# A merged counting loop and the first aggregation of a graph network: order of the one-hots, place of the bounds, waits per block

**Trace summary.** The page is one execution under the profiler, slowest core; times in us unless marked ns, Lnnn a source line. Parts: engine busy times, 40 slices in busy tenths (PEclk is TensorE's granted clock), DMA queues, the critical chain, the costliest instruction groups (busy, mean ns, idle before and its releaser), DMA issues.

```text
span 2958.1 us, 52403 instructions
## 1 busy us (share of the span) xinstructions
PE 2565.2 (87%) x14479; PEld 2416.0 (82%) x14513; DVE 1549.8 (52%) x2724; ACT 1133.6 (38%) x1977; POOL 833.3 (28%) x1090
## 2 busy tenths in 40 slices
PE   0666779859999999999999999678878889988799
PEld 0244579859999999999999999657778789978799
DVE  7754443463344434433444343488754687687634
ACT  3111242223444444444444444365532246446421
POOL 1677300004555555555555555100000000000000
PEclk9998889989999999999999999899989999989899
DMA  4100011144555555555555554687730200011102
GB/s 166 54 1 1 0 40 38 48 159 165 176 176 187 191 186 177 177 178 172 179 186 191 186 176 144 210 299 252 237 120 33 85 28 10 11 43 54 54 11 95
DMA packets 116745, 361.99 MB, mean 122 GB/s; under 512 B 22254, under 2 KB 22722, under 8 KB 116642
## 3 DMA queue, kind: packets, MB, share of 16 engines
q1 hardware_dynamic: 78241, 224.33, 22.0%
q0 software_dynamic: 38464, 137.17, 13.4%
HBM read 271.90 MB, written 93.37 MB: 123 GB/s over the span
## 4 chain that ended last, share of the span: by engine, by line
PE 77%; DVE 9%; issue 6%; ACT 3%; DMA 3%; DVEq 2%; ACTq 0%; SPq 0%; POOL 0%; POOLq 0%
PE ps L1352 51%; PE ps L1407 12%; PE ps L1343 5%; PE ps L1466 4%; PE ps L1541 3%; DMA land<-messages 1%; DVE h_act L999 1%; ACT land L750 1%; DVE w_a L924 1%; DVE land L1053 1%; DVEq L1184 1%; DMA land<-in_L_gnn_W 1%; ACT agg_w L760 1%; DVE land L1012 0%; DVE xw L1310 0%
## 5 line engine op out<-in xcount | busy, mean ns | idle before, releaser
L1352 PE MATMUL ps<-w_a,h_t 128*128 128x384 f32 x5580 | 1022.1, 339 | 1.9 <-DVE h_t L930 1.5
L1352 PEld LDWEIGHTS ps<-w_a,h_t 128*128 128x128 f32 x5580 | 971.5, 190 | 6.5 <-DVE h_t L930 3.9
L1407 PE MATMUL ps<-xw,agg_w 128*128 128x384 f32 x2800 | 528.6, 351 | 86.4 <-DVE agg_w L1024 55.3
L1407 PEld LDWEIGHTS ps<-xw,agg_w 128*128 128x128 f32 x2800 | 516.6, 198 | 95.3 <-issue 85.4
L1352 PE MATMUL ps<-xw,h_t 128*128 128x384 f32 x3132 | 577.3, 341 | 0.0
L1257 DVE TENSOR_TENSOR h_t<-ps,h_t 128x256 fp32r<-128x256 f32 x516 | 218.4, 423 | 678.4 <-ACT h_t L858 475.0
L1352 PEld LDWEIGHTS ps<-xw,h_t 128*128 128x128 f32 x3132 | 548.9, 188 | 0.0
L858 ACT ACTIVATE h_t<-ps 128x256 fp32r<-128x256 f32 x516 | 198.2, 384 | 669.5 <-PE ps L1352 443.3
L659 POOL DMA_INDIRECT messages<-land,rec_stage x172 | 199.6, 1161 | 353.0 <-ACT land L852 349.6
L1343 PE MATMUL ps<-ident,land 128*128 128x128 f32 x1398 | 196.8, 278 | 91.8 <-DVE land L937 33.3
L1343 PEld LDWEIGHTS ps<-ident,land 128*128 128x128 f32 x1398 | 168.8, 143 | 105.3 <-issue 44.8
(11 more groups left out here) (212 smaller groups left out, 2034.0 us busy)
## 6 DMA issues: line engine op xcount, KB each, us to landing
land<-in_L_gnn_W_rel SPq DMA_DIRECT2D x68, 1152.0 KB
land<-messages SPq DMA_DIRECT2D x92, 768.0 KB, 5.7
land<-x_state SPq DMA_DIRECT2D x40, 384.0 KB, 3.1
land<-in_L_gnn_W SPq DMA_DIRECT2D x10, 1152.0 KB
x_state<-land SPq DMA_DIRECT2D x30, 384.0 KB, 2.3
adj<-x_state SPq DMA_DIRECT2D x10, 384.0 KB, 3.0
h_act<-x_state SPq DMA_DIRECT2D x1, 3840.0 KB
h_table<-h_act SPq DMA_DIRECT2D x10, 384.0 KB, 2.3
```

The source lines that it names most:

```text
L1352: ins = pe.matmul(acc(h), h_t[:, a, k, :], w[:, b, k, h * HF:(h + 1) * HF], start=(k == 0 and a == 0 and b == 0), stop=(stop and k == KB - ...
L1407: ins = pe.matmul(ps[:, 2 + 2 * u + h, 0:wide], agg_w[:, a, b, :], xw[:, c, b, h * HF:h * HF + wide], start=first, stop=last, skip_group_c ...
```

**Old kernel.**

| | us |
|---|---|
| median of 3 runs | 2950.74 |
| the profiled execution's own time | 2960.18 |
| its span | 2958.1 |
| TensorE busy | 2565.2 (87%) |
| VectorE busy | 1549.8 (52%) |
| ScalarE busy | 1133.6 (38%) |
| the 519 recorded L1466 matmuls, busy | 122.9 |
| idle of TensorE just before L1466 | 74.8 |
| idle of TensorE just before L1407, all six aggregations | 86.4 |

**Computes.**

```python
h = x @ W
deg = segment_sum(ones, dst)              # self-loops included
dinv = where(deg > 0, rsqrt(deg), 0.0)
out = segment_sum(h[src] * dinv[src] * dinv[dst], dst) + b
cnt = segment_sum(ones, edge_type * n + dst)   # for the second layer
```

**Change tried.** VectorE's loop: in a quad the source one-hots 0 and 1 are written ahead of the destination and type ones, each when its own buffer is free; one increment of `C.hot` now stands for both, so a quad has three increments and TensorE's waits are renumbered. The quads of tile 0 are taken out ahead of the loop, and the loop turns from tile 1: a turn begins with the copy, the inverse and the low halves of the tile before, with the three loads between the inverse and the low halves, and ends with the quads. The last tile's part stands behind the loop. TensorE loads its bounds at the head of a tile, ahead of the waits and the zeroing. At the seam the two conversions of tile 0's counts are made ahead of the scaled tiles, and TensorE's products of `L0a` wait for the scaled tiles one by one.

```diff
             def agg_gcn(n):          # ScalarE
...
-                high(0, False)
+                if n != "L0a":
+                    high(0, False)
...
             act.activation(small[:, 7, 0:NT], deg[:], ACT.Sqrt).then_inc(C.root, 1)
+            first_counts_high()
             act.wait_ge(C.dinv, 1)
...
             def agg_gcn(n):          # VectorE
-                low(0)
-                if n == STAGES[0]:
-                    dve.sem_inc(g.ofree, 2)
+                if n != STAGES[0]:
+                    low(0)
...
                     j = column(c0, q, q0, 0, ECP - QUAD)
-                    dve.wait_ge(C.mm, q * QUAD + 1)
-                    source(0)
+                    for k in range(2):
+                        dve.wait_ge(C.mm, q * QUAD + (k + 1))
+                        source(k)
                     dve.wait_ge(C.mm, q * QUAD + QUAD)
...
-                    for k in range(1, QUAD):
+                    for k in range(2, QUAD):
                         source(k).then_inc(C.hot, 1)
...
+            one_hots(0, *quads(dve, 0))
+            with dve.Fori(1, NT) as t:
+                first_copy(t - 1)
+                inverse(t - 1)
+                tile_quads = quads(dve, t)
+                first_low(t - 1)
+                one_hots(t, *tile_quads)
+            first_copy(NT - 1)
+            inverse(NT - 1)
+            first_low(NT - 1)
...
             dve.sem_inc(F.ofree, 2)
+            dve.sem_inc(G["L0a"].ofree, 2)
+            counts_low(G["L0a"], 0)
             with dve.Fori(0, NT) as t:
                 dve.wait_ge(F.ohigh, t + 1)
...
                         def block_products(b, parts):      # TensorE
+                            if n == "L0a":
+                                pe.wait_ge(T[n].ofree, b + 3)
...
             def count_tile(t, first):
+                q0, q1 = bounds(pe, ctl_quad, t, QMAX)
                 pe.wait_ge(C.evac, t)
                 pe.wait_ge(C.inv, t)
...
-                q0, q1 = bounds(pe, ctl_quad, t, QMAX)
                 with pe.Fori(q0, q1) as q:
                     for k in range(QUAD):
-                        pe.wait_ge(C.hot, q * QUAD + (k + 1))
+                        pe.wait_ge(C.hot, q * (QUAD - 1) + max(k, 1))
```

More of the change, by code:

```diff
@@ L721, in root_and_relu, with counts_high, first_counts_high @@
                 act.activation(tile_rows(h_act, t), tile_rows(h_act, t), ACT.Relu).then_inc(s.act, 1)
+            def counts_high(g, t, busy):
+                for k in range(2):
+                    if busy:
+                        act.wait_ge(g.mm, 2 * t + (2 * g.first + k - 1))
+                    act.activation(agg_w[:, 0, BH * k:BH * (k + 1), :], adj[:, BH * k:BH * (k + 1), ds(t * P, P)], ACT.Copy)\
+                       .then_inc(g.high, 1)
+            def first_counts_high():
+                counts_high(G["L0a"], 0, False)
             def agg_gcn(n):
@@ L726, in high @@
                 def high(t, busy):
[L727 to L731, removed]
-                high(0, False)
+                    counts_high(g, t, busy)
+                if n != "L0a":
+                    high(0, False)
                 def one(t, u, more, _):
@@ L1015, in finish, with counts_low @@
                     normalize(g, t, xtile, 3 * t + 1 if n in S else 2 * t)
+            def counts_low(g, t):
+                for k in range(2):
+                    dve.wait_ge(g.high, 2 * t + (2 * g.first + k + 1))
+                    b = slice(BH * k, BH * (k + 1))
+                    dve.tensor_tensor(agg_w[:, 1, b, :], adj[:, b, ds(t * P, P)], agg_f[:, 0, b, :], ALU.subtract)\
+                       .then_inc(g.low, 1)
             def agg_gcn(n):
@@ L1020, in low @@
                 def low(t):
[L1021 to L1025, removed]
-                low(0)
-                if n == STAGES[0]:
-                    dve.sem_inc(g.ofree, 2)
+                    counts_low(g, t)
+                if n != STAGES[0]:
+                    low(0)
                 dve.wait_ge(bias_land, 16 * (BIAS_ORDER.index(n) + 1))
@@ L1178, in _, with first_copy, inverse, first_low @@
             F = T["L0a"]
-            with dve.Fori(0, NT) as t:
-                q0, q1, c0 = quads(dve, t)
+            def first_copy(t):
+                dve.wait_ge(LN.act, t + 1)
+                dve.wait_ge(F.turned, KG * t)
+                dve.tensor_copy(rows[:, 2, :], tile_rows(h_act, t)).then_inc(F.copied, 1)
+            def inverse(t):
+                dve.wait_ge(C.evac, t + 1)
+                inv = tile_rows(inv_cnt, t)
+                dve.tensor_scalar(inv, ps_flat[:, NP:NP + NR], 1.0, None, ALU.max).then_inc(C.chain, 1)
+                dve.wait_ge(C.chain, t + 1)
+                dve.sem_inc(turn_taken, 1)
+                dve.reciprocal(inv, inv).then_inc(C.inv, 1)
+            def first_low(t):
+                for g in range(KG):
+                    dve.wait_ge(F.high, KG * t + (g + 1))
+                    dve.tensor_tensor(h_t[:, 1, 2 * g:2 * g + 2, :], first_group(g), h_t[:, 0, 2 * g:2 * g + 2, :].bitcast(F32),
+                                      ALU.subtract).then_inc(F.low, 1)
+            def one_hots(t, q0, q1, c0):
                 with dve.Fori(q0, q1) as q:
```

**Forecast.** TensorE bounds the kernel, waiting on VectorE's one-hots in the counting loop, with VectorE's loads setting tile heads. Terms -8.4 + 1.7 + 0.5 - 7 - 6.7 + 0.5 = -19.4 us from the 2950.74 us median: 2931 us, range 2917 to 2949.

**After the run.** Change in run time: -1.1%.

The changed kernel takes 2917.3 us (median of 4 runs, 2916.8 to 2918.5), the one before 2952.05 us on the same chip (4 runs, 2941.2 to 2956.5). The ratio is 0.9888, with 95% between 0.9861 and 0.9916: 34.8 us faster. I had said 2931 us with 2917 to 2949. The sign is right and the time lies in the range, but only 0.3 us inside its lower end, and outside the forecast's own 2924 to 2937: the gain is nearly twice the 19.4 us forecast. The span went from 2958.1 to 2914.8 us and the mean granted clock from 0.955 to 0.965.

What follows compares the result with a forecast made beforehand.

Steps and rivals of the forecast that it cites:

- The heads: Heads of tiles 2 to 9 in the counting loop: quads start 1.05 us earlier each, -8.4 us in all.
- The clock: Slow quads after tile heads: shorter idle keeps TensorE's clock up in some tiles, -7 us, bounds 0 and -17.8.
- the clock never falls: Rival for quads after heads: the whole 17.8 us of slow-clock excess goes, -30.2 us in all, 2920.5 us; chance 0.14.
- Tile 1: Tile 1's head: loads exposed before tile 0's low halves delay its first quad, +1.7 us, bounds 0.5 to 2.7.
- Tile 0: Tile 0's first quad: source 1 stands in front while the loads stay exposed, +0.5 us.
- The order: Quads in the middle of a tile: source 1 ahead and three increments leave them at 3.56 us, 0 us.
- The seam: Between counting loop and L0a: tile 0's products run beside the scaling, tile 1 starts 0.3 us later, -6.7 us.
- The waits: Ten waits a tile in L0a, satisfied from tile 1 on: +0.5 us, at most 3.6.
- The slow turn of VectorE's loop: Rival: VectorE's loop turn, now before the copy TensorE's transposes need, delays it; +16.5 us, 2967 us; chance 0.05.
- The loads stay in TensorE's way: Rival at tile heads: TensorE's two loads take all 2.44 us, clock unchanged; -5.4 us, 2945 us; chance 0.17.
- The change doesn't do what it says: Rival in the counting loop: the two sources ahead shorten no quad; already in the forecast, no separate chance.

Runs made afterwards that it cites:

- e10: The kernel before, unchanged, profiled a second time; counting loop 293.2 us, span 2950.5 us.
- e2: The kernel before with only TensorE's two bounds loaded at the tile's head, ahead of the waits and zeroing; 2937.7 us, ratio 0.9973.
- e5: The changed kernel with one-hots in the old order and TensorE's bounds back behind the zeroing; 2915.3 us, ratio 0.9886.
- e8: The changed kernel with one more, unused, bound load on TensorE at each head; 2929.5 us, ratio 0.9947.
- e1: The kernel before with only source one-hots 0 and 1 ahead of the destination ones and three increments a quad; 2952.7 us, ratio 1.0026.
- e4: The kernel before with only the seam's early conversions and L0a's block-by-block waits; 2939.8 us, ratio 0.9979.
- e7: The kernel before with the three zeroing matmuls of each head made three times over; 2930.4 us, ratio 0.9944.
- e3: The kernel before with only VectorE's loop turned, one-hots in the old order and TensorE's bounds unmoved; 2923.2 us, ratio 0.9915.
- e9: The changed kernel with three waits in place of one before each block of L0a; 2922.8 us, ratio 0.9913.
- e6: e5 with TensorE's loop turned too, its bounds loaded behind the previous tile's 36 products; 2908.3 us, ratio 0.9865.

**Why the prediction was right, and where its size was off.**

The account, from e10 to the change, 23.4 us of loop:

- the clock 14.2 us: ten slow quads (13.7) less tile 1's (1.3), and one in tile 0 (1.8) that the other profile of the kernel before does not have either, so this last piece is chance (e2, e5 and e8 have a second slow quad in tile 0, the other kernels none);
- eight heads 9.4 us, 3.83 us on average from the last transposes to the first matmul of the quad in e10 and 2.65 us in the change;
- tile 1's later start -0.2 us.

With 6.3 us of seam that is 29.7 us. The rest of the 34.8 us lies where the change does nothing: what follows L0a took 2488.5 us in e10 and 2482.6 us in the change, and the median of the kernel before is 2952 us in the 4 runs here but 2946 us in the 25 runs of e1 to e4. So the forecast's sum of 19.4 us was 10.3 us short in its terms, and some 5 us came from elsewhere. That the time is still in the range owes as much to the range's width as to the sum.

- **The heads, -8.4 us:** right, -9.4. The two loads took 1.6 us and not the 1.8 us reckoned from VectorE's three.
- **The clock, -7 us:** mis-sized, and the step that failed. It said: "Tiles 3 to 7 have another idle of 0.9 to 1.9 us just before, behind late low halves, which stays; there I give back 1.5 us of 11.3." That idle belonged to one execution (e10), and one stretch of 2.4 to 2.6 us at the head was enough for the fall without it. The term measured 14.2 us against e10, and 16.5 us (17.8 - 1.3) against the profile that I had. e7 shows it by itself: 15.5 us, tile 0's 1.8 us included. Here "the clock never falls" was the rival that was right for tiles 2 to 9; tile 1 alone remained. The chance of 0.14 for it rested on the same second idle.
- **Tile 1, +1.7 us:** too much. By the weight loads its quad starts 60.8 us behind the loop's start (139.93 - 79.16) in place of 60.1 (139.01 - 78.89), +0.65 us, and against e10, without tile 0's slow quad, +0.2 us. The low halves do come later, at 136.00 in place of 134.17. But TensorE's two loads, put behind the transposes in full, are now hidden beside them, and of the 1.11 us that it idled in front of this quad nothing is left:

```profile
136.57 2.37 PE L1512 MATMUL ps<-ident,land 128*128 128x128 f32 x10 [2.14 <-DVE h_t L1205]
...
138.88 1.25 PE L1490 MATMUL ps<-land,ident_bf 128*128 128x512 bf16 x3
...
139.93 0.25 PEld L1496 LDWEIGHTS ps<-land 128*128 128x128 bf16 x2
```

- **Tile 0, +0.5 us:** nothing. Its quad comes 4.36 us behind the loop's start (83.52 - 79.16) in place of 4.33 (83.22 - 78.89). The second source costs its 0.5 us, but VectorE, which still ends last here, begins its first source after 2.48 us of idle in place of 2.91, now that its loads for tile 0 stand ahead of the loop. In e3, with the old order, tile 0's quad does come 0.40 us earlier (82.85 - 78.75 in place of 83.22 - 78.72):

```profile
81.64 1.02 DVE L1212 TENSOR_SCALAR land<-iota_n,edge 128x1280 bf16<-128x1280 uint16 x2 [2.48 <-issue]
```

- **The order, 0 us:** right, 3.56 us a quad. e1 adds what it costs where VectorE is late, and e5 that it is not late in the change.
- **The seam, -6.7 us:** right, -6.3 between the profiles, -6.6 by e4. The pace at which tile 0 follows the scaling (9.5 us for 10 blocks) and the start of tile 1 came as worked out.
- **The waits, +0.5 us:** nothing that shows, by e9.
- **The slow turn of VectorE's loop** did not come. Behind tile 2's last source the copy follows without a gap and is done 0.6 us before TensorE's transposes:

```profile
186.75 0.74 DVE L1212 TENSOR_SCALAR land<-iota_n,edge 128x1280 bf16<-128x1280 uint16 x1
187.42 0.54 DVE L1192 COPY land<-h_act 128x768 f32 x1
...
188.56 0.70 PEld L1504 LDWEIGHTS ps<-ident,land 128*128 128x128 f32 x6
```

- **The loads stay in TensorE's way:** refuted, 1.6 us and not 2.44. **The change doesn't do what it says:** so it is for the sources and, by e3 and e5, for TensorE's bounds, which give 8.7 us only while VectorE's loop is not turned (e2). The gain of the loop in the change is VectorE's turned loop alone.

**What to carry to other kernels.**

Values that an engine loads for a loop's bounds belong where that engine has a full queue or waits anyway, and on every engine of the chain: turning VectorE's loop gave 23 us. With that done, moving TensorE's loads to the head gave nothing, and moving them behind its products took another 11.5 us out of the loop (269.5 to 258.0). Idle of TensorE has a second price, the clock of what follows it; count slow stretches in the trace, and fill the gap with work to learn how large that price is. A term that rests on a stretch which not every tile shows wants a second execution first.

**What the runs showed of the hardware that was not expected.**

- Nine zeroing matmuls in place of three at each head, six of them of no use, made the kernel 18.4 us faster (e7).
- Two value loads on TensorE's sequencer cost 1.4 us of idle between the weight loads where they stand behind the zeroing (e3, e5), 1.6 to 1.7 us of idle between matmuls where they stand ahead of it with two waits (e9 and the change), and a further one costs 0.64 us (e8); with 36 products queued ahead of them they open no idle (e6).
- Equal idle does not settle the clock: behind 2.71 us of it one quad of e4 ran at full speed (2.18 us) and another was slow (3.52 us), and with the longer 3.1 to 3.2 us of e1 two of eight heads still kept it.
- The part behind L0a takes 2480 to 2493 us in the twelve profiled executions, without a change to it. e5 and e6 show this in their times as well: 2909 and 2911 against 2920 and 2921 us, 2904 and 2905 against 2912 and 2915 us. Why was not found.
